# GpSimd evaluates part of the score function of an arccos attention as a polynomial, beside ScalarE

**Trace summary.** The page is one execution under the profiler, slowest core; times in us unless marked ns, Lnnn a source line. Parts: engine busy times, 40 slices in busy tenths (PEclk is TensorE's granted clock), DMA queues, the critical chain, the costliest instruction groups (busy, mean ns, idle before and its releaser), DMA issues.

```text
span 5139.0 us, 37936 instructions
## 1 busy us (share of the span) xinstructions
PE 3060.0 (60%) x10488; PEld 820.4 (16%) x10622; DVE 4018.2 (78%) x4298; ACT 4788.6 (93%) x1261; POOL 1943.9 (38%) x678
## 2 busy tenths in 40 slices
PE   5445555555555544564457655665666566565799
PEld 3001111111111000010011111111111111111344
DVE  5778888888888877787688777877877787778577
ACT  4999999999999999999999999999999999999521
POOL 3344435543454334433443344334433443344000
PEclk8766777777777677657767678786867867686799
DMA  3000010000000000000011101010100101010200
GB/s 93 6 6 22 20 29 27 29 20 26 23 29 22 29 9 11 10 10 2 12 30 33 31 25 37 18 41 7 53 11 27 35 27 37 8 48 2 83 33 13
DMA packets 98897, 132.57 MB, mean 26 GB/s; under 512 B 37095, under 2 KB 74614, under 8 KB 98743
## 3 DMA queue, kind: packets, MB, share of 16 engines
q1 hardware_dynamic: 97167, 127.55, 8.0%
q0 software_dynamic: 576, 2.10, 0.1%
q10 hardware_dynamic: 1000, 1.31, 0.1%
HBM read 98.82 MB, written 31.98 MB: 25 GB/s over the span
## 4 chain that ended last, share of the span: by engine, by line
ACT 59%; issue 19%; DVE 11%; PE 8%; DMA 0%; DVEq 0%; ACTq 0%; SPq 0%
ACT X L1554 15%; ACT X L1527 12%; ACT X L1538 11%; ACT X L1546 10%; ACT X L1574 6%; PE psum L1794 3%; DVE X L1212 3%; DVE ncol L1222 3%; ACT X L1570 2%; DVE X L1198 2%; ACT L1538 1%; PE psum L1043 1%; PE psum L1017 1%; PE psum L1126 1%; PE psum L1058 1%
## 5 line engine op out<-in xcount | busy, mean ns | idle before, releaser
L1480 POOL TENSOR_TENSOR X<-X 128x2048 f32<-128x2048 f32 x504 | 1798.1, 3601 | 2082.7 <-DVE X L1198 2082.7
L1017 PE MATMUL psum<-stacks 128*128 128x512 bf16 x3962 | 1616.9, 500 | 990.1 <-DVE X L1212 464.0
L1212 DVE TENSOR_TENSOR X<-psum,X 128x1024 f32<-128x1024 f32 x1024 | 1189.0, 1220 | 467.3 <-ACT X L1538 444.0
L1198 DVE TENSOR_SCALAR X<-psum 128x1024 f32<-128x1024 f32 x1024 | 1196.9, 1219 | 133.8 <-PE psum L1017 102.8
L1043 PE MATMUL psum<-X,vp 128*32 128x512 f32 x4096 | 674.6, 822 | 978.7 <-DVE vp L1235 978.7
L1222 DVE TENSOR_REDUCE ncol<-X 128x4 f32<-128x8192 f32 x111 | 963.7, 8682 | 229.8 <-ACT X L1574 207.3
L1546 ACT ACTIVATE X<-X 128x4096 f32<-128x4096 f32 (+1 forms) x192 | 898.0, 4740 | 9.6 <-DVE X L1212 9.5
L1538 ACT ACTIVATE X<-X 128x4096 f32<-128x4096 f32 x256 | 904.8, 3605 | 0.7
L1554 ACT ACTIVATE X<-X,consts 128x16384 f32<-128x16384 f32 x64 | 892.9, 13951 | 0.8
L1527 ACT ACTIVATE X<-X,consts 128x8192 f32<-128x8192 f32 x126 | 889.7, 7108 | 0.0
L1574 ACT ACTIVATE X<-X 128x8192 f32<-128x8192 f32 x111 | 775.1, 7024 | 2.0
(11 more groups left out here) (207 smaller groups left out, 1470.2 us busy)
## 6 DMA issues: line engine op xcount, KB each, us to landing
V<-expert_w SPq DMA_DIRECT2D x64, 512.0 KB, 3.6
stacks<-qk_parts SPq DMA_DIRECT2D x256, 64.0 KB
stacks<-qk_parts SPq DMA_DIRECT2D x62, 192.0 KB
head_out<-evac SPq DMA_DIRECT2D x32, 256.0 KB, 2.0
qk_parts<-V SPq DMA_DIRECT2D x192, 32.0 KB, 1.5
qk_parts<-X SPq DMA_DIRECT2D x42, 128.0 KB, 2.0
expert_w<-u_t SPq DMA_DIRECT2D x17, 256.0 KB, 2.6
rows<-in_L_ffn_Wr_dram SPq DMA_DIRECT2D x16, 256.0 KB, 2.8
```

The costliest lines, as they stand in the source:

```text
L1017: return nc.tensor.matmul(dst, stacks[:, 1, buf, keys:keys + P], stacks[:, 0, buf, q0:q0 + n], start=True, stop=True)
L1198: nc.vector.tensor_scalar(X[:, m % 2, i, j * CW:(j + 1) * CW], ps_cos[j % 2], -CLIP, CLIP, ALU.max, ALU.min).then_inc(cos_ok, 1)
L1212: nc.vector.tensor_tensor(part, ps_cos[j % 2], part, ALU.mult).then_inc(cos_ok, 1)
L1480: nc.gpsimd.tensor_tensor(own, own, own, ALU.mult).then_inc(square_ok, 1)
```

**Old kernel.**

| | before |
|---|---|
| median of three runs | 5139.83 us (5137.31 to 5144.29) |
| profiled execution: own time / span | 5140.75 us / 5139.0 us |
| ScalarE (ACT) busy | 4788.6 us, 93% |
| VectorE (DVE) busy | 4018.2 us, 78% |
| TensorE (PE) busy | 3060.0 us, 60% |
| GpSimd (POOL) busy | 1943.9 us, 38% |
| granted TensorE clock, mean | 0.74 |
| chain that ended last | ACT 59%, issue 19%, DVE 11%, PE 8% |

**Computes.**

```python
q = _l2norm(to_heads(q)); k = _l2norm(to_heads(k)); v = to_heads(v)
cos = jnp.einsum('bhsd,bhtd->bhst', q, k)
g_dist = jnp.arccos(jnp.clip(cos, -1.0 + EPS, 1.0 - EPS))
attn_score = (1.0 + g_dist) ** (-2 - 1.2)
n_r = jnp.sum(attn_score, axis=-1)
n_c = jnp.sum(attn_score, axis=-2)
k_tilde = n_r[..., :, None] ** -1 * attn_score * n_c[..., None, :] ** -1
probs = k_tilde / jnp.maximum(jnp.sum(k_tilde, axis=-1, keepdims=True), 1e-12)
out = jnp.einsum('bhst,bhtd->bhsd', probs, v)
```

**Change tried.** For 62 of the 64 half-heads (all but the first and the last), ScalarE leaves out the first 768 of the 16384 columns in Arctan, in the second Ln and in Exp. GpSimd takes those 768 columns as soon as the first VectorE multiplication of the half-head has written them, evaluates a polynomial of degree 13 in the tangent and squares it in place. The polynomial takes seven operations with immediates (tensor_scalar) and fourteen of two tensors (tensor_tensor) on 128 x 768 float32, in three new buffers. They stand in GpSimd's order ahead of the squares of the half-head after; where there are token_parts, these stand between the first half of the polynomial and the second. The column sum of VectorE also waits for the polynomial, and the first Ln, whose two pieces were 4 and 4 tiles, is cut into 5 and 3.

```diff
--- before.py
+++ after.py
@@ -38,6 +38,13 @@
     LN_EPS = 1e-5
     TINY = 1e-12
 
+    WIDTH = 768
+    HALF_POWER = (0.22074544, 0.2747732, 0.27789333, 0.16783102, 0.04685655,
+                  -0.00211988, 0.0055489684, 0.011366735, 0.00030105538, -0.0049138735,
+                  0.000107382955, 0.00195573, 1.1141572e-05, -0.00035675603)
+    PAIRS = len(HALF_POWER) // 2 - 1
+    POWER_STEPS = 2 + 3 * PAIRS
+
     x_rows = x.rearrange("b s d -> (b s) d")
     out_rows = out.rearrange("b s d -> (b s) d")
 
@@ -85,6 +92,9 @@
         gate2 = sb("gate2", [P, 2, NX], fp32)
         gate2_t = sb("gate2_t", [NX, 2, P], fp32)
         small2 = sb("small2", [P, 256], fp32)
+        series = sb("series", [P, WIDTH], fp32)
+        square_t = sb("square_t", [P, WIDTH], fp32)
+        pair = sb("pair", [P, WIDTH], fp32)
         ident = sb("ident", [P, P], fp32)
         identb = sb("identb", [P, P], bf16)
         consts = sb("consts", [P, 4], fp32)
@@ -624,6 +634,8 @@
         sums_ok = sem("sums_ok")
         atan_ok = sem("atan_ok")
         log2_ok = sem("log2_ok")
+        series_ok = sem("series_ok")
+        power_ok = sem("power_ok")
         score_ok = sem("score_ok")
         nc_ok = sem("nc_ok")
         vp_ok = sem("vp_ok")
@@ -710,7 +722,7 @@
         side_step = sem("side_step")
         t_in = sem("t_in")
 
-        LOG_PIECES = ((0, 4), (4, 8))
+        LOG_PIECES = ((0, 5), (5, 8))
         HALF_PIECES = ((0, 2), (2, 4), (4, 6), (6, 8))
         ATAN_PIECES = ((0, 4), (4, 6), (6, 8))
         EXP_PIECES = ((0, 4), (4, 8))
@@ -839,6 +851,15 @@
 
             return not (isinstance(k, int) and (expert(k, m) >= TOKENS or (k == 0 and m < 3)))
 
+        def powered(k, m):
+
+            return not (isinstance(k, int) and 4 * k + m in (0, NB - 1))
+
+        def rest_of(k, m, a, b):
+
+            skip = WIDTH if a == 0 and powered(k, m) else 0
+            return X[:, m % 2, a:b, :].rearrange("p t s -> p (t s)")[:, skip:]
+
         def old_token(k, m):
 
             return not (isinstance(k, int) and k == 0)
@@ -1219,6 +1240,8 @@
                     if not ends(k, m) and summed(m, beside, piece):
                         dve.sem_inc(sums_ok, 1)
                     elif not ends(k, m):
+                        if a == 0 and powered(k, m):
+                            hold(dve, power_ok, n)
                         nc.vector.reduce_sum(ncol[:, a:b], X[:, m % 2, a:b, :], AX.X).then_inc(sums_ok, 1)
                         dve.wait_ge(sums_ok, n * len(EXP_PIECES) + piece + 1)
 
@@ -1479,6 +1502,34 @@
                     own = X[:, m % 2, i, :]
                     nc.gpsimd.tensor_tensor(own, own, own, ALU.mult).then_inc(square_ok, 1)
 
+                def power_start(k, m):
+
+                    n = 4 * k + m
+                    own = X[:, m % 2, 0, 0:WIDTH]
+                    hold(pool, cos_ok, mults(n, 0) - PER + 1)
+                    nc.gpsimd.tensor_tensor(square_t[:, :], own, own, ALU.mult).then_inc(series_ok, 1)
+                    nc.gpsimd.tensor_scalar(series[:, :], own, HALF_POWER[-1], HALF_POWER[-2], ALU.mult, ALU.add
+                                            ).then_inc(series_ok, 1)
+
+                def power_pair(k, m, j):
+
+                    n = 4 * k + m
+                    own = X[:, m % 2, 0, 0:WIDTH]
+                    before = (n - 1) * POWER_STEPS + 2 + 3 * (PAIRS - 1 - j)
+                    hold(pool, series_ok, before)
+                    nc.gpsimd.tensor_scalar(pair[:, :], own, HALF_POWER[2 * j + 1], HALF_POWER[2 * j], ALU.mult, ALU.add
+                                            ).then_inc(series_ok, 1)
+                    nc.gpsimd.tensor_tensor(series[:, :], series[:, :], square_t[:, :], ALU.mult).then_inc(series_ok, 1)
+                    hold(pool, series_ok, before + 2)
+                    nc.gpsimd.tensor_tensor(series[:, :], series[:, :], pair[:, :], ALU.add).then_inc(series_ok, 1)
+
+                def power_end(k, m):
+
+                    n = 4 * k + m
+                    hold(pool, series_ok, n * POWER_STEPS)
+                    nc.gpsimd.tensor_tensor(X[:, m % 2, 0, 0:WIDTH], series[:, :], series[:, :], ALU.mult
+                                            ).then_inc(power_ok, 1)
+
                 def token_parts(t):
 
                     hold(pool, tk_qn, t)
@@ -1493,8 +1544,17 @@
                     nc.gpsimd.tensor_tensor(tk_parts[:, 2, :], tk_rest, tk_parts[:, 1, :], ALU.subtract).then_inc(tk_low, 1)
 
                 def emit(k, m, beside):
+                    raised = has(k, m + 1) and powered(k, m + 1)
+                    if raised:
+                        power_start(k, m + 1)
+                        for j in range(PAIRS - 1, PAIRS // 2 - 1, -1):
+                            power_pair(k, m + 1, j)
                     if beside == "weights" and old_token(k, m):
                         token_parts(expert(k, m))
+                    if raised:
+                        for j in range(PAIRS // 2 - 1, -1, -1):
+                            power_pair(k, m + 1, j)
+                        power_end(k, m + 1)
                     if has(k, m + 2):
                         for i in range(BT):
                             square(k, m + 2, i)
@@ -1542,7 +1602,7 @@
                     n = 4 * k + m
                     for a, b in ATAN_PIECES:
                         act.wait_ge(cos_ok, mults(n, b - 1))
-                        own = tiles(m, a, b)
+                        own = rest_of(k, m, a, b)
                         nc.scalar.activation(own, own, ACT.Arctan).then_inc(atan_ok, 1)
 
                 def scores(k, m, beside):
@@ -1550,7 +1610,7 @@
                     n = 4 * k + m
                     nc.scalar.preload_act_table_set("natural_log_exp_and_others")
                     act.wait_ge(atan_ok, (n + 1) * len(ATAN_PIECES))
-                    own = tiles(m, 0, BT)
+                    own = rest_of(k, m, 0, BT)
                     nc.scalar.activation(own, own, ACT.Ln, bias=theta_c, scale=-2.0).then_inc(log2_ok, 1)
                     act.wait_ge(log2_ok, n + 1)
                     if ends(k, m):
```

**Estimate beforehand.** ScalarE, 93% busy, was taken to bound the kernel. From 5140 us, 40 saved in half-heads without tokens and 157 lost in those with tokens gave about 5255 us, range 5150 to 5400.

**Effect.** New time over old: 1.0444, so slower.

| | before | after |
|---|---|---|
| median | 5139.49 us (5137.31 to 5144.29, 4 runs) | 5368.58 us (5366.79 to 5369.05, 4 runs) |
| ratio | | 1.0444, 95% interval 1.0426 to 1.0462 |
| span of the profiled execution | 5139.0 us | 5365.0 us |
| ScalarE busy | 4788.6 us, 93% | 4682.1 us, 87% |
| GpSimd busy | 1943.9 us, 38% | 3842.1 us, 72% |

The kernel became 4.4% slower. ScalarE does 107 us less work, and yet the end comes 226 us later in the trace. Four parts of the page of the kernel after: busy time, the chain that ended last, the squares of the earlier trace rows with two groups of the polynomial, and the two groups of the earlier trace rows.

The account below looks back on a forecast made before the run.

Parts of the forecast that it names:

- ScalarE is freed of 1.9 us a half-head: On ScalarE, leaving 768 columns out of Arctan, Ln and Exp frees 1.9 us a half-head, at most 119 us.
- GpSimd closes a circle of 72 us: Ln to first product 11.4 us, polynomial 32, squares 28.5: 72 us; 46 half-heads without tokens gain 40 us in all.
- a line through two other rows: GpSimd operations of three different tensors: 1158 ns for 512 columns, 2346 ns for 1024, so about 1.75 us for 768.
- The 0.82 us for an operation with immediates: In GpSimd's polynomial, each of the seven operations with immediates was estimated at 0.82 us.
- A half-head with tokens takes 82.6 us: GpSimd's loop with the token wait: 82.6 us against 72.7, 10 us lost in each of 16, 157 us in all.
- The sum, +115 us: Whole kernel: 5140 us, less 40 without tokens, plus 157 with tokens, about 5255 us; chance of slower 0.81.
- its upper side: Range up to 5400 us, in case GpSimd's operations with immediates or its pauses cost more and lengthen every half-head.
- The way in which it could have been faster: GpSimd operations a quarter shorter: 46 half-heads keep 1.9 us, 16 lose little, about 5090 us; chance of faster 0.14.

**Why the prediction was right about the direction, and where its sizes missed.**

**Main cause.** The change gives ScalarE 1.9 us less a half-head, and puts 33.7 us of GpSimd work ahead of the squares that ScalarE's next Ln needs. GpSimd then closes a circle of its own, from the last square over Ln, Sigmoid and first product back to GpSimd, that is longer than ScalarE's own work: 74.2 us for 70.7 us without tokens, and 85 us with tokens, where GpSimd also stands still 7.1 us in the middle of the polynomial. With the polynomial left out the kernel took 5036 us; with all of GpSimd's operations kept, but twenty of the twenty-one put on constants behind the squares, 5070 us; as changed, 5369 us. About 300 of the 333 us between the first and the last are thus the place in the order, and 34 us the amount of work.

**Point by point.**

- *ScalarE is freed of 1.9 us a half-head, 119 us at most.* Right. Ln over 15616 columns took 13311 ns for 13951 ns, and without the polynomial the half-heads without tokens went from 72.7 to 70.7 us. With tokens they only went from 73.3 to 73.1 us, as ScalarE there waited for VectorE's products (37.1 us in 15 waits), so the whole was worth about 105 us, not 119.
- *GpSimd closes a circle of 72 us, so that 1 us a half-head is still kept.* The mechanism was right, and this is the term that was mis-sized. The polynomial lasts 33.7 us, not 32: an operation with two different input tensors took 1.83 us for 768 columns where a line through two other rows gave 1.75, and the gaps of 0.18 to 0.20 us behind dependent operations came to 3.0 us, where the forecast's sum leaves 2.3. One of these two rows, 1158 ns for 512 columns, has a bf16 operand in the code and lies under the line through the all-float32 operations of 384 and 768 columns (1280 ns); that the operand is the reason was not tested. The 0.82 us for an operation with immediates came from no row; it was 0.83 to 0.84 us. From the last square to the polynomial it was 12.0 us, not 11.4. These 2.3 us are more than the margin: the circle is 74.2 us, above the 72.7 to 73.3 us of before, and the half-heads without tokens, which were to bring 40 us, cost about 47. Their sign was forecast wrongly.
- *A half-head with tokens takes 82.6 us.* The order of events was right: first half of the polynomial, idle time until the token norms are done, token_parts, second half, squares. It took 84.6 us on average, 11.3 us more than before, where 10 had been forecast. One of them in the trace has 24.2 us from the start of the polynomial to token_parts, 4.2 us for these, 16.2 us for the second half, 28.5 us for the squares and 12.0 us back: 85 us. The way from the last square to token_parts (36.2 us) had been taken as 34.6.
- *The sum, +115 us, came out at +229 us.* The direction held, though it had been forecast from the half-heads with tokens alone, and the others, entered as a gain, lost time as well. The range held by luck in part: the time is 31 us below its end, and its upper side had been made long in case the immediates or the pauses of GpSimd cost more, which is only a part of what happened (0.7 us of the 2.3 us are pauses). The central value is half of the loss. Of the difference of some 110 us between the forecast and the traces, about 80 us come from the half-heads without tokens (with the parts of the kernel ahead of and behind them) and about 30 us from those with tokens.
- *The way in which it could have been faster, to about 5090 us: operations of GpSimd a quarter shorter.* They were not shorter, and it would not have been enough: by the figures above, with a quarter off the second half, a half-head with tokens would still last about 81 us (an estimate). With 384 columns, where an operation with two different input tensors took 1.01 us and ScalarE saves half as much, the kernel was still 0.35% slower than before (ratio 1.0035, interval 1.0023 to 1.0047), as the wait for the norms stayed. Only with that wait moved behind the polynomial as well did it become faster (0.9884).

**What confirms the circle rather than a general load.** The last piece of the first Ln was made 1.7 us longer, with GpSimd's work unchanged, and the half-heads of every kind became 1.7 us longer: 5474 us, 106 us more. Were GpSimd's amount of work the limit, the time would have stayed; it is busy 70 to 72% of the time in both. Nor is it TensorE's clock, which was granted alike in both (0.72).

**What the prediction had not seen at all.** GpSimd's operations hold up VectorE's small ones. In the changed kernel this is mostly off the path: the multiplication that makes vp went from a mean of 238 to 1266 ns (30.3 to 160.8 us in all, of the 221 us by which VectorE became busier), but behind it VectorE waits for ScalarE's Sigmoid in any case (8 to 14 us in three half-heads of its trace). It shows when only the order is mended: with token_parts behind the polynomial of 768 columns, GpSimd no longer idles 7.1 us in its middle, but the token norms now run beside it and take 13.8 us instead of 6.1, and the half-heads with tokens are paced by VectorE at 81.3 us instead of the 78 that GpSimd alone would need. The kernel took 5313 us, 55 us less than as changed, where 105 us had been expected.

**Left open.** Whether the real polynomial of 768 columns could stand in another order that keeps 70.7 us a half-head was not tried: in the run with 5070 us the twenty operations read constants, and nothing waited for their result. How much of that run's 34 us is the vp multiplication alone was not isolated either.

**What to carry to other kernels.**

An engine that is busy 38% of the time has no 62% to give away at any place in its order: add up the circle that runs through it (what it waits for, the new work, the old work that others wait for) and compare that with the pace of the slowest engine; if the two are within two or three microseconds, the forecast hangs on the gaps between small operations. Work put in front of an operation that the critical engine needs costs its full length as soon as the circle is the longer one, and a wait for a third engine in the middle of it ends when that engine is ready, however short the work around it is made. Before an order is mended, look at what the idle time was shielding: here it kept GpSimd and VectorE's small operations apart.

**What the runs showed of the hardware that was not expected.**

Some VectorE operations wait until an operation of GpSimd has ended. The clearest line is the vp multiplication in the changed kernel, 64 columns with two operands in SBUF, beside the squares:

```profile
1015.22 3.52 DVE L1258 TENSOR_TENSOR vp<-V,vp 128x64 f32<-128x64 f32 x1 [0.18 <-DVE vp L1249]
...
2098.17 0.23 DVE L1258 TENSOR_TENSOR vp<-V,vp 128x64 f32<-128x64 f32 x1 [0.18 <-DVE vp L1249]
```

The first runs while GpSimd squares (3.6 us each) and takes 3.52 us, the second while GpSimd is idle and takes 0.23 us. The column sums of VectorE (one operand, 8.7 us), the clips and the products, whose other operand comes from PSUM (1219 ns on average in both kernels), did not become longer. The Trainium skill, page "SBUF — State Buffer", section "Who interferes with whom", says that a VectorE instruction with two SBUF inputs contends with a GpSimd instruction that reads SBUF, that the shared pair of ports is an exclusive lock, so that one waits for the other, and that sums (tensor_reduce) on this chip never contend. The traces agree on all three: 3.52 for 0.23 us; with token_parts behind the polynomial, VectorE's ends 0.04 to 0.06 us behind those of GpSimd's operations; and 8.7 us for the sums in both kernels. One-operand operations on 33 columns were held up as well (1.59 us for 0.18 us). The same section of the Trainium skill lets an operation with one SBUF input contend only in a two-port mode, and no run here tells which mode they ran in.

GpSimd's operation with two different float32 input tensors took 1006 to 1010 ns for 384 columns and 1822 to 1831 ns for 768, about 2.13 ns a column and 0.19 us besides; with one tensor as both operands 1466 ns for 768, and the form with immediates 835 ns. The Trainium skill, page "GPSIMD Engine Reference", section "2.1 Instruction dispatch", gives about 2.5 cycles an element as the floor with two inputs, and the same page gives a clock of 1.2 GHz in its specifications, from which an estimate of 2.1 ns follows; the slope of the runs with two different inputs agrees. With one tensor as both operands the slope from 768 to 2048 columns is 1.67 ns (1466 and 3601 ns), under that estimate of a floor, and there the measurement decides.
